# Context banks, side banks and late pieces in a two-layer graph attention kernel

## What was changed

From the second group on, contexts of layer 0 go around banks 4, 5 and 6, and all side jobs of that stretch use bank 7. The first context in bank 6 waits for the last side job there. The side job that makes the biases' product moves from unit 36 to 31, with what hangs on it; the Q projections of later groups go in three pieces instead of four; GpSimd's sums of biases go to units 2 and 6 of the second group, VectorE's residual sums one unit earlier, the four steps of `make_wa` seven units later. In layer 1 VectorE makes the products and low parts of pieces 4 to 7 too, at steps given by two tables. The rows of a are broadcast in two halves of 512 columns, each with its own wait.

```diff
@@
 def context_bank(k):
 
-    return k - (UNITS - 2) if k >= UNITS - 2 else 4 + k % 2
+    if k >= UNITS - 2:
+        return k - (UNITS - 2)
+    return 4 + (k % 2 if k < PER_G else k % 3)
+
+
+def unit_ahead_in_bank(k):
+    return next((i for i in range(k - 1, -1, -1) if context_bank(i) == context_bank(k)), None)
@@
-    jobs += [(("Q", 1, 0), 26, 2), (("Q", 1, 1), 28, 2)]
+    jobs += [(("Q", 1, 0), 26, 2), (("Q", 1, 1), 28, 2), (("bias", 0, 0), 31, 1)]
     for g in range(1, NG):
         at = [(("T1", g - 1, 0), 6, 1), (("T1", g - 1, 1), 7, 1), (("Wo", g - 1, 0), 9, 2), (("Wo", g - 1, 1), 11, 2)]
-        if g == 1:
-            at += [(("bias", 0, 0), 4, 1)]
         if g >= 2:
             at += [(("T2", g - 2, 0), 4, 1), (("T2", g - 2, 1), 5, 1), (("AB", g - 2, 0), 13, 2),
                    (("AT", g - 2, 0), 16, 1)]
         if g + 1 < NG:
-            at += [(("Q", g + 1, 0), 18, 4), (("Q", g + 1, 1), 22, 4)]
+            at += [(("Q", g + 1, 0), 18, 3), (("Q", g + 1, 1), 22, 3)]
@@
+EARLY_JOBS = sum(u < PER_G for _, u, _ in SIDE_JOBS)
@@
-            bank[job] = SIDE + len(prior) % 2
+            single = len(FIRST_JOBS) + EARLY_JOBS <= i < len(FIRST_JOBS) + len(SIDE_JOBS)
+            side = 1 if single else 1 - side
+            bank[job] = SIDE + side
@@
+FIRST_IN_SIX = next(k for k in range(UNITS) if context_bank(k) == SIDE)
+LAST_IN_SIX = [job for job, u, _ in SIDE_JOBS if BANK[job] == SIDE][-1]
@@
-BY_VECTOR = (2, 3)
+BY_VECTOR = (2, 3, 4, 5, 6, 7)
 EARLY_PIECES = 2
 W_HIGH_AT = {14: 2, 17: 3, 28: 4, 36: 5, 44: 6, 52: 7}
+PRODUCT_AT = {19: (4, 0), 22: (4, 1), 26: (5, 0), 29: (5, 1), 34: (6, 0), 37: (6, 1), 42: (7, 0), 45: (7, 1)}
+LOW_AT = {31: 4, 39: 5, 47: 6, 55: 7}
@@ load_a
-                if i >= 2:
-                    sp.wait_ge(s_st, M_AT[i - 2, NT - 1] + 1)
-                src = a_dram[2 * half:2 * half + 2, h, :].partition_broadcast(P)
-                sp.dma_start(a_bc[:, i % 2, :].rearrange("p (g n) -> p g n", g=2), src).then_inc(s_abc[i % 2], DMA)
+                for q in range(2):
+                    if i >= 2:
+                        sp.wait_ge(s_st, M_AT[i - 2, NT - 1] + 1 + (q if i == 4 else 3 * q))
+                    src = a_dram[2 * half + q:2 * half + q + 1, h, :].partition_broadcast(P)
+                    sp.dma_start(a_bc[:, i % 2, q * GROUP:(q + 1) * GROUP].rearrange("p (g n) -> p g n", g=1),
+                                 src).then_inc(s_abc[i % 2], DMA)
@@ GpSimd, layer 0
-                if g == 1 and u in (6, 7):
-                    add_biases(0, u - 6)
+                if g == 1 and u in (2, 6):
+                    add_biases(0, u // 4)
@@ context0
-                if 2 <= k < UNITS - 2:
-                    pe.wait_ge(*((s_add, adds_until(k - 2)) if unit(k - 2)[1] else (s_sc, k - 1)))
+                if k == FIRST_IN_SIX:
+                    pe.wait_ge(*used(LAST_IN_SIX))
+                elif 2 <= k < UNITS - 2:
+                    old = unit_ahead_in_bank(k)
+                    pe.wait_ge(*((s_add, adds_until(old)) if unit(old)[1] else (s_sc, old + 1)))
@@ VectorE, post
-                if u in (11, 13) and j == 2:
+                if u in (10, 12) and j == 2:
                     resid(("Wo", g, u // 2 - 5))
@@ VectorE, layer 0
-                if k == PER_G + 5:
+                if k == PER_G:
                     finish_bias(("bias", 0, 0))
-                if k == PER_G + 9:
+                if k == PER_G + 8:
                     less_bias()
-                if 19 <= k - PER_G < 23:
-                    make_wa(k - PER_G - 19)
+                if 26 <= k - PER_G < 30:
+                    make_wa(k - PER_G - 26)
@@ VectorE, layer 1
                 mask1(m)
+                if m in PRODUCT_AT:
+                    product(*PRODUCT_AT[m])
+                if m in LOW_AT:
+                    products_low(LOW_AT[m])
                 beside1(m)
```

More of the change, by code:

```diff
@@ L148 @@
 SIDE = 6
+EARLY_JOBS = sum(u < PER_G for _, u, _ in SIDE_JOBS)
 def places():
-    bank, prior, last = {}, {}, {}
+    bank, prior, last, side = {}, {}, {}, 1
     for i, job in enumerate(ORDER):
@@ L1120, in step @@
                 if jt == 0:
-                    act.wait_ge(s_abc[i % 2], DMA * (i // 2 + 1))
+                    act.wait_ge(s_abc[i % 2], 2 * DMA * (i // 2 + 1))
                 if m >= 4:
```

## The computation

```python
# layer 0: N = 2048 nodes, F = 256, 4 heads of 64, 8 chunks of 256 neighbours
scores = clip(einsum('bhnd,bhjcd->bhnjc', q, kc) / 8, -10, 10)
scores = where(mask == 0, -10, scores)
attn = softmax(scores, axis=-1)                    # within one chunk
ctx = einsum('bhnjc,bhjcd->bhnd', attn, vc)        # summed over the chunks
out = layernorm(ctx @ Wo.T + bo + x) * gamma + beta
x = layernorm(x + out)
# layer 1
Wh = x @ W
e = leaky_relu(s_src[i] + s_dst[j], 0.2)           # s = Wh . a, by head
alpha = softmax(where(adj != 0, e, -inf), over j)
x = layernorm(x + elu(alpha @ Wh))
```

## Baseline

| | |
|---|---|
| median of three runs | 580.44 us |
| the profiled execution, its own time | 581.81 us |
| its span in the trace (slowest core) | 580.0 us |
| TensorE matmul busy | 506.9 us (87%) |
| VectorE busy | 478.9 us (83%) |
| ScalarE busy | 466.1 us (80%) |
| GpSimd busy | 306.0 us (53%) |
| mean granted TensorE clock, slowest core | 0.977 |

### One profiled run, no edit

One profiled execution on the slowest core, in us unless ns is written; L12 is line 12 of the kernel. 1 busy time (PEld: TensorE's weight loads), 2 busy tenths in 40 slices (PEclk: granted clock), 3 DMA queues, 4 the chain that ended last, 5 costly groups with the idle time before them and its releaser, 6 DMA issues.

```text
span 580.0 us, 21529 instructions; the slowest of 8 cores (570.3 to 580.0 us)
## 1 busy us (share of the span) xinstructions
PE 506.9 (87%) x9166; PEld 421.1 (73%) x9166; DVE 478.9 (83%) x884; ACT 466.1 (80%) x931; POOL 306.0 (53%) x206
## 2 busy tenths in 40 slices
PE   4999899888878899879898978789949999999992
PEld 3677677565646567657676656679949999999992
DVE  1688888889999988899889897676866888999975
ACT  1588888886878997889997978867975989988693
POOL 0366557587986978898968995730141400000101
PEclk9999999999979999999999998999999999999997
DMA  6742535521323422123431120110140332110013
GB/s 199 181 111 57 128 75 135 119 88 41 109 69 78 103 83 75 40 73 110 98 88 38 50 51 15 37 38 2 21 58 3 91 73 62 40 35 9 3 40 108
DMA packets 32239, 41.13 MB, mean 71 GB/s; under 512 B 2640, under 2 KB 20752, under 8 KB 32144
## 3 DMA queue, kind: packets, MB, share of 16 engines
q1 hardware_dynamic: 30864, 39.23, 26.7%
q10 hardware_dynamic: 1280, 0.53, 0.4%
HBM read 29.23 MB, written 4.23 MB: 58 GB/s over the span
## 4 chain that ended last, share of the span: by engine, by line
PE 47%; ACT 19%; DVE 19%; issue 10%; DMA 3%; SPq 1%; DVEq 0%; POOL 0%; ACTq 0%; POOLq 0%
PE ps L934 12%; PE ps L886 9%; PE ps L939 7%; PE ps L867 7%; DVE room L1432 7%; ACT room L1032 5%; ACT room L1125 4%; ACT ps L1072 4%; PE ps L767 4%; PE ps L810 4%; DMA room<-room 2%; DVE room L1486 2%; DVE room L1457 2%; PE ps L771 2%; DVE edge L1237 2%
## 5 line engine op out<-in xcount | busy, mean ns | idle before, releaser
L605 POOL TENSOR_TENSOR room<-room 128x1024 f16<-128x1024 f32 x111 | 215.4, 1949 | 89.3 <-ACT room L1032 88.9
L886 PEld LDWEIGHTS ps<-room 128*128 128x128 bf16 (+1 forms) x4096 | 140.9, 99 | 61.8 <-issue 43.1
L1032 ACT ACTIVATE room<-room,consts 128x1024 f32<-128x1024 f32 x128 | 149.0, 1164 | 43.7 <-DVE room L1432 43.0
L934 PE MATMUL ps<-room 128*128 128x130 bf16 (+3 forms) x2048 | 168.4, 213 | 8.9 <-issue 4.2
L886 PE MATMUL ps<-room 128*128 128x65 bf16 (+1 forms) x4096 | 147.5, 195 | 32.5 <-DVE room L1457 26.4
L1432 DVE SCALAR_TENSOR_TENSOR room<-ps,clip_hi 128x1024 f32<-128x1024 f32 x128 | 154.8, 1210 | 17.8 <-PE ps L867 15.8
L1125 ACT ACTIVATE room<-adj_in,ab 128x1024 bf16<-128x1024 f32 (+1 forms) x144 | 141.0, 1046 | 20.9 <-DVE room L1486 20.1
L939 PE MATMUL ps<-room,edge 128*128 128x65 bf16 (+1 forms) x1536 | 137.4, 194 | 4.3 <-issue 4.3
L934 PEld LDWEIGHTS ps<-room 128*128 128x128 bf16 x2048 | 130.4, 98 | 14.4 <-issue 9.9
L867 PE MATMUL ps<-room 128*128 128x512 f16 x512 | 133.0, 383 | 2.4 <-DMA room<-room 1.7
L939 PEld LDWEIGHTS ps<-room,edge 128*128 128x128 bf16 x1536 | 118.5, 97 | 1.1 <-issue 1.1
(11 more groups left out here) (116 smaller groups left out, 494.8 us busy)
## 6 DMA issues: line engine op xcount, KB each, us to landing
adj_in<-adjT SPq DMA_DIRECT2D x32, 512.0 KB, 4.2
room<-room SPq DMA_DIRECT2D x32, 128.0 KB, 2.4
adj_in<-a_scratch SPq DMA_DIRECT2D x8, 512.0 KB, 7.1
xt_wh<-xT SPq DMA_DIRECT2D x4, 512.0 KB, 6.3
xk<-x SPq DMA_DIRECT2D x4, 512.0 KB, 4.7
x_scratch<-xk SPq DMA_DIRECT2D x4, 512.0 KB, 4.0
xt_wh<-x_scratch SPq DMA_DIRECT2D x4, 512.0 KB, 3.7
room<-room SPq DMA_DIRECT2D x28, 64.0 KB, 2.5
```

The lines of the kernel that those rows point to most:

```text
L605: nc.gpsimd.tensor_tensor(probs_lo[:, k % LOWS, :, :], probs[:, k % PROBS, :, :], probs_hi[:, k % PROBS, :, :], ALU.subtract).then_inc(s_l ...
L886: last = nc.tensor.matmul(ps[:, context_bank(k), t * DV:t * DV + width], p[:, slot, j, t * P:t * P + P], v[:, c, h, j, :], start=(j == 0 a ...
L934: last = nc.tensor.matmul(o[:, 0:DX if both else DV], g_bufs[:, m % 4, tok], w[:, h, jt, 0:DX if both else DV], start=first, stop=False, s ...
L1032: nc.scalar.activation(probs[:, k % PROBS, :, :], probs[:, k % PROBS, :, :], ACT.Exp, scale=0.125, bias=consts[:, 0:1]).then_inc(s_e0, 1)
```

## Measured

The kernel now needs 3.7% more time.

The changed kernel takes 601.46 us (median of four, 598.96 to 603.59) against 580.29 us for the kernel before in the same series: ratio 1.0368, 95% interval 1.033 to 1.0407. It is slower, by 21 us.

A forecast was written before the change was run, and what follows sets the result against it. Layer 0 was taken as a ring of engines that busy VectorE (49.38 of 52 us) lets close up by only about a twentieth. Sum: 580.4 - 8 - 2 + 4 + 2 = 576.4, said as 576 us; range 566 to 586 us.

The forecast's parts named there:

- strongest counter-case: Layer 0: the single side bank costs 21 us against 10 gained, ending at about 593 us; slower by over 2% had 0.10.
- 14 close jobs: Side jobs of layer 0 that follow a neighbour with no unit between; the forecast counted about 14.
- -8 for the third context bank: Layer 0: contexts wait for the sum three units back, removing most of 21.6 us of TensorE waits; 8 us gained.
- -2 for the spreading: Layer 0: four steps preparing layer 1's attention weights and GpSimd's sums of biases leave crowded units; 2 us gained.
- +4 for the side bank: Layer 0: about 14 side jobs wait for the job directly ahead, half a microsecond each, half hidden; 4 us lost.
- +2 for layer 1: Layer 1: VectorE takes over products and low parts, GpSimd's silence may shorten its masks a little; 2 us lost.
- the one wait that I named beside it: TensorE's single 1.8 us stand for ScalarE's copy of a turned tile, cited beside the side bank's price.
- sum of 10.5 us more on VectorE: Layer 1, mostly 440 to 500 us: eight products at 0.70 us and four low parts at 1.24 us, 10.5 us in all.

## Afterwards

### Why the prediction was wrong

The prediction was 576 us, 566 to 586, with 0.10 for slower by over 2%; the kernel took 601.5 us, 3.7% longer. Its strongest counter-case, that the single side bank costs 1.5 us at each of 14 close jobs, is what happened in its kind. That its size fits too, 21 us there and 19.8 us measured, is partly luck: in the trace it is some ten waits of 0.8 to 4.5 us, 27.7 us in all, over a third of them at jobs that the 14 leave out. In the terms of the sum, the forecast was -8 for the third context bank, -2 for the spreading, +4 for the side bank and +2 for layer 1; measured are +4.1 for the third bank, +19.8 for the side bank and -2.6 for all else together.

**The main cause.** From the second of layer 0's four groups on all side jobs (turns, projections, preparation of layer 1) share one PSUM bank. A job cannot start before ScalarE or VectorE has used the one ahead, and these come to it late: a turn's copy of 0.67 us began 5.0 us after the turn's end. Jobs stand in the next unit or the one behind it, a unit being one of the group's 32 steps of scores and contexts, of 2.6 us each before. TensorE stands in front of it, and the contexts and scores behind it stand too. With the side jobs on two banks and contexts on two, all else as changed, the kernel took 577.2 us; with the side jobs on one bank and contexts still on two, 596.6 us, 19.8 us more by the ratios.

**The side bank's price was mis-sized; this is the step that failed.** I took half a microsecond at each of 14 jobs, half of it hidden, 4 us in all; it cost 19.8 us. No row stood for the half microsecond: the one wait that I named beside it, 1.8 us for ScalarE's copy of a turned tile, is of a job at the end of layer 0 for its own input, and stands unchanged in the changed kernel and with the banks put back. The trace before had the price: a turn's copy began 3.4 us after the turn's end, in a queue that is busy 80% of the time. After the change TensorE waited 27.7 us for uses of side jobs between 150 and 390 us, up to 4.5 us at once. The count was short too: 10.6 of the 27.7 us are at jobs with a free unit ahead of them, behind a Q projection, which ScalarE and then VectorE have to read; one such projection was filled at about 162.8 us and its bank free at 170.9. With the copies put ahead of the unit's scalings only 3 us came back, within the noise; with the jobs spread over the units 13.6 of 22.1 us did, by the cores with at least 0.96 of the clock, all of it in the twelve units of the turns and the output projection.

**Removing 21.6 us of context waits was to gain 8 us; it gained nothing.** The waits did fall to 1.1 us. But from two to three context banks, on the single side bank, the kernel went from 596.6 to 601.5 us, 4.1 us worse by the ratios. TensorE came earlier to the next gate, a side job's copy or a clip, and waited there: on the slowest core of either run the context waits fell by 14.6 us, while 10.7 us of waits of scores for clips appeared and those for side jobs rose from about 22 to about 28 us. With three banks, but each context held until the sum two units back as before, the median of the cores with at least 0.96 of the clock was 592.3 us, that of two banks 591.7 us and that of the change 596.5 us. The wait held TensorE back where it was ahead of the other engines: it was slack, not cost. What the third bank would do beside two side banks was not tried; the eight banks do not hold that.

**Spreading the crowded units was to gain 2 us; that is not seen.** With the banks put back, the 32 units of the second group took 87.0 to 89.1 us on the eight cores, before 85.5 to 88.3. On one core the first twelve took 30.1 us, before 31.5, and the rest 59.0, before 54.0. The stall of the steps that prepare the attention weights moved with them. Before, TensorE stood 3.8 us for a sum while VectorE did 3.52 us of that work; at its new place in the changed kernel it waited 3.1 us for a clip that stood behind 2.46 us of it.

**The pieces on VectorE were to lose 2 us; they were no loss.** The sum of 10.5 us more on VectorE was right in its terms, 0.69 us a product and 1.23 us a low part. But some of the masks got much shorter. VectorE's wide masks, 440 to 560 us, before and then after (busy us, mean ns, idle before):

```profile
L1486 DVE TENSOR_TENSOR room<-room,edge 128x1024 bf16<-128x1024 bf16 x77 | 54.8, 747 | 7.2 <-ACT room L1125 4.2 <-PE ps L939 2.9
```

```profile
L1504 DVE TENSOR_TENSOR room<-room,edge 128x1024 bf16<-128x1024 bf16 x92 | 60.3, 685 | 8.4 <-PE ps L957 4.3 <-ACT room L1143 4.0
```

The mean is 685 ns instead of 747 with GpSimd silent. In the kernel before too the wide masks take 686 ns where GpSimd is silent (480 to 500 us), and 900 where it is busy for 5.12 us (440 to 460 us); between 440 and 480 us only the four that ran beside GpSimd's work were longer than 0.7 us, up to 2.7 us. And VectorE was not full: 53.7 of the 60 us from 440 to 500 us with the change, 52.4 before. The Trainium skill, "SBUF — State Buffer", section "SBUF: two separate sides", states that VectorE and GpSimd share one pair of ports as an exclusive lock, held for a whole instruction, which an operation of VectorE with two inputs in SBUF, as a mask is, takes against one of GpSimd that reads SBUF; the long masks beside GpSimd's work agree with it. With the banks put back, from the last clip of layer 0 to the end took 219.4 us on the slowest core (575.3 - 355.9), before 225.2 (580.0 - 354.8); by the medians of the eight cores 216.8 and 220.8 us. That part of the kernel is faster by about 4 us; that the pieces alone do it, rather than the halved broadcasts, was not run by itself.

### What to carry to other kernels

Before a double buffer is made single, take from the trace how long its contents lie until the reader gets to them, from the end of the write to the start of the read, not how long the read takes: here 5.0 us against 0.67 us. A long wait in a table need not be lost time: here the waits for contexts' sums went from 15.7 to 1.1 us and the kernel got slower. Ask at which gate the engine will stand next if the wait is taken away. If a bank must be given up, the jobs on it have to stand further apart than that delay, which is longer where two engines read one after the other, and the schedule has to have room for it.

The Trainium skill, "Perfetto Trace Analysis", section "Matmuls", advises to rotate independent groups of matmuls through different PSUM banks, so that one is read while the next is filled; the run with the side jobs back on two banks agrees, 577.2 us against 596.6 us.

### What the runs showed that was not expected

More freedom for TensorE made the kernel slower: from two to three context banks on the single side bank the time rose by 0.7%, and the mean granted clock fell, from 0.965 to 0.973 on the eight cores of the run with two to 0.948 to 0.965 on those of the change. In the change, on its slowest core, contexts behind five stands of 2.8 to 4.5 us ran at the lower level in part or whole (up to 1.96 us for 32 matmuls that else take 1.13), behind two others of 3.1 and 3.3 us they did not; with two banks the lower level is seen behind stands of 2.6 to 3.6 us. With three banks and the old wait six of eight cores had 0.967 to 0.973 of the clock again, and the time of two banks. Part of what a stand costs is thus paid after it. How much of the 21 us that part is, the runs do not separate.
